# Layer 1's scores spread by two small DMAs through DRAM in place of two matmuls, with alpha one step later

## What was changed

Si is copied in single precision to a column in SBUF. The sync engine stores the column to a row of 128 values in DRAM (128 elements of 4 bytes), waits for it to land, and reads the row back onto all 128 partitions (64 KB). ScalarE's lk reads that tile in place of the bank. The two matmuls, the scaled identity, and the split of si go. Alpha and all behind it run one step later: MIX1 is 5 in place of 4, with a new stage SELF1 = 4 for the copy of the 512-wide product out of b_xw1, and every later lag is one higher. sj and s1 get three buffers in place of two. On all engines the stages stand in another order within a step (most of the full diff is such reordering, left out here). The core of it:

```diff
-MIX1 = 4
-RES1 = 5
-TURN2 = 6
-L2 = 6
-DOT2 = 7
-V2 = 8
-GATE2 = 9
-TURN3 = 10
-L3 = 10
-DOT3 = 11
-GATE3 = 13
-STAT3 = 14
-OUT = 19
+SPREAD = 3
+SELF1 = 4
+MIX1 = 5
+RES1 = 6
+TURN2 = 7
+L2 = 7
+DOT2 = 8
+V2 = 9
+GATE2 = 10
+TURN3 = 11
+L3 = 11
+DOT3 = 12
+GATE3 = 14
+STAT3 = 15
+OUT = 20
...
-HI3 = 4
+HI3 = 5
 MEAN_V2 = 2
 M2 = 3
 MEAN3 = 4
 BIAS_SUM = 1
 SCORES = 0
-LO1 = 1
+LO1 = 2
 SCORES_LO = 2
-BIAS = 3
-SUM_QK2 = 2
+BIAS = 2
+SUM_QK2 = 1
 CENTRE_V2 = 3
...
+SJ = 3
+S1 = 3
...
+    si_row = [nc.dram_tensor(f"si_row{r}", (P,), F32, kind="Internal").ap() for r in range(2)]
...
-        ident_s = sb("ident_s", [P, P], F16)
...
-        si = sb("si", [P, 2, 2], F16)
-        sj = sb("sj", [P, 2, 1])
+        si = sb("si", [P, 4])
+        si_rows = sb("si_rows", [P, 2, P])
+        sj = sb("sj", [P, SJ, 1])
...
-        s1 = sb("s1", [P, 2, 2 * D])
+        s1 = sb("s1", [P, S1, 2 * D])
...
+                if (g := at(s, SPREAD)) is not None:
+
+                    sp.wait_ge(si_done, g + 1)
+                    if g >= 2:
+                        sp.wait_ge(si_spread[g % 2], 16 * (g // 2))
+                    sp.dma_start(si_row[g % 2].rearrange("(p o) -> p o", o=1), si[:, g % 4:g % 4 + 1])\
+                        .then_inc(si_stored[g % 2], 16)
+                    sp.wait_ge(si_stored[g % 2], 16 * (g // 2 + 1))
+                    wait(sp, lk_done, g - 1)
+                    sp.dma_start(si_rows[:, g % 2, :], si_row[g % 2].partition_broadcast(P))\
+                        .then_inc(si_spread[g % 2], 16)
+                if s >= 0 and s // QUAD + 3 < NQ:
+                    q = s // QUAD
+                    if s % QUAD == 0:
+
+                        wait(sp, res_done[0], q * QUAD)
+                        load_xt((q + 3) * QUAD, (q + 4) * QUAD, xt_loaded[(q + 3) % 4])
                     if s % QUAD == 1:
                         load_adj(q + 3)
-                    if s % QUAD == 0:
-
-                        wait(sp, res_done[0], q * QUAD)
...
                 if (g := at(s, MIX1)) is not None:
+                    act.wait_ge(si_spread[g % 2], 16 * (g // 2 + 1))
+                    act.wait_ge(sij_done, g + 1)
+                    sc.activation(lk[:, g % 2, :], si_rows[:, g % 2, :], ACT.Prelu, bias=sj[:, g % SJ, :],
+                                  alpha=SLOPE).then_inc(lk_done, 1)
+                if (g := at(s, SELF1)) is not None:
                     act.wait_ge(xwa_done, g + 1)
-                    wait(act, res_done[1], g - 1)
-                    sc.activation(s1[:, g % 2, :], b_xw1[:], ACT.Copy, scale=1.0 / SCALE).then_inc(s1_done, 1)
+                    wait(act, res_done[1], g + 1 - S1)
+                    sc.activation(s1[:, g % S1, :], b_xw1[:], ACT.Copy, scale=1.0 / SCALE).then_inc(s1_done, 1)
+                if (g := at(s, MIX1)) is not None:
+                    act.wait_ge(lk_done, g + 1)
+                    wait(act, alpha_done, g - 1)
...
-                if (g := at(s, MIX1)) is not None:
-                    act.wait_ge(spread_done, g + 1)
-                    sc.activation(lk[:, g % 2, :], b_y1[:, D + 2:D + 2 + P], ACT.Prelu, bias=sj[:, g % 2, :],
-                                  alpha=SLOPE).then_inc(lk_done, 1)
-                    act.wait_ge(lk_done, g + 1)
-                    wait(act, alpha_done, g - 1)
-                    sc.activation(ex[:, g % 2, :], lk[:, g % 2, :], ACT.Exp, scale=1.0 / PROD).then_inc(ex_done, 1)
...
-                if (g := at(s, L1)) is not None:
-                    r = g % 2
-                    dve.wait_ge(y1_done, g + 1)
-                    wait(dve, spread_done, g - 1)
-                    v.tensor_scalar(si[:, r, 0:1], b_y1[:, D:D + 1], 1.0 / SCALE, None, ALU.mult).then_inc(si_hi, 1)
...
-                if (g := at(s, L1)) is not None:
-                    r = g % 2
-                    wait(dve, lk_done, g - 1)
-                    if g == 0:
-                        dve.wait_ge(score_ready, 2)
-                    v.tensor_tensor(sj[:, r, :], b_y1[:, D + 1:D + 2], score_c[:], ALU.add)
-                    dve.wait_ge(si_hi, g + 1)
-                    v.scalar_tensor_tensor(out=si[:, r, 1:2], in0=b_y1[:, D:D + 1], scalar=1.0 / SCALE,
-                                           in1=si[:, r, 0:1], op0=ALU.mult, op1=ALU.subtract).then_inc(si_lo, 1)
...
+                if (g := at(s, L1)) is not None:
+                    dve.wait_ge(y1_done, g + 1)
+                    wait(dve, lk_done, g + 1 - SJ)
+                    if g == 0:
+                        dve.wait_ge(score_ready, 2)
+                    if g >= 4:
+                        dve.wait_ge(si_stored[g % 2], 16 * (g // 2 - 1))
+                    v.tensor_copy(si[:, g % 4:g % 4 + 1], b_y1[:, D:D + 1]).then_inc(si_done, 1)
...
+                if (g := at(s, L1)) is not None:
+                    v.tensor_tensor(sj[:, g % SJ, :], b_y1[:, D + 1:D + 2], score_c[:], ALU.add).then_inc(sij_done, 1)
...
-                if (g := at(s, MIX1)) is not None:
-                    pe.wait_ge(si_lo, g + 1)
-                    if g == 0:
-                        pe.wait_ge(scaled_ident, 1)
-                    for h in range(2):
-                        m = mm(b_y1[:, D + 2:D + 2 + P], si[:, g % 2, h:h + 1].to_broadcast([P, P]), ident_s[:],
-                               start=False, stop=(h == 1), skip_group_check=True)
-                    m.then_inc(spread_done, 1)
...
-                    wait(pe, lk_done, g)
+                    wait(pe, y1_done, g)
+                    wait(pe, sij_done, g)
```

More of the change, by code:

```diff
@@ L267, in gnn_stack @@
         y1_done = sem("y1_done")
-        si_hi = sem("si_hi")
-        si_lo = sem("si_lo")
-        spread_done = sem("spread_done")
+        si_done = sem("si_done")
+        sij_done = sem("sij_done")
+        si_stored = [sem(f"si_stored{r}") for r in range(2)]
+        si_spread = [sem(f"si_spread{r}") for r in range(2)]
         lk_done = sem("lk_done")
@@ L365, in _ @@
                         load_xt((q + 3) * QUAD, (q + 4) * QUAD, xt_loaded[(q + 3) % 4])
+                    if s % QUAD == 1:
+                        load_adj(q + 3)
             sp.wait_ge(stored, 16 * (G // 2))
@@ L409, in _ @@
                     gp.tensor_tensor(rstd[:, 1:5, t], veps[:, 1:5, t], minus_half[:], ALU.pow).then_inc(rstd_done, 1)
+                if (g := at(s, RES1)) is not None:
+                    pool.wait_ge(relu1_done, g + 1)
+                    gp.tensor_tensor(x[:, g, :], x[:, g, :], s1[:, g % S1, 0:D], ALU.add).then_inc(res_done[1], 1)
+                if (g := at(s, SELF1)) is not None:
+                    if g == 0:
+                        pool.wait_ge(bias_ready, 1)
+                    pool.wait_ge(s1_done, g + 1)
+                    gp.tensor_tensor(s1[:, g % S1, 0:D], s1[:, g % S1, 0:D], bias1[:], ALU.add).then_inc(biased_done, 1)
+                if (g := at(s, RES1)) is not None:
+                    pool.wait_ge(hi2_done, g + 1)
+                    gp.tensor_tensor(nat2[:, g % NAT2, 1, :], x[:, g, :], nat2[:, g % NAT2, 0, :], ALU.subtract)\
+                        .then_inc(lo2_done, 1)
                 if (g := at(s, L0)) is not None:
@@ L477, in _ @@
                                   scale=X_SCALE).then_inc(xt0_hi, 1)
+                if (g := at(s, RES1)) is not None:
+                    act.wait_ge(h1_done, g + 1)
+                    sc.activation(s1[:, g % S1, 0:D], s1[:, g % S1, 0:D], ACT.Relu).then_inc(relu1_done, 1)
+                if (g := at(s, TURN2)) is not None:
+                    act.wait_ge(turn2_done, g + 1)
+                    wait(act, v_done[2], g + 1 - XT2)
+                    sc.activation(xt2[:, g % XT2, :, :].rearrange("p c n -> p (c n)"), b_turn2[:], ACT.Copy)\
+                        .then_inc(xt2_done, 1)
+                if s == HI1:
+                    act.wait_ge(w1_loaded, 32)
+                    sc.activation(w1[0][:, :, 0:3 * D], wk_f, ACT.Copy,
+                                  scale=SCALE).then_inc(w1_hi, 1)
+                if (g := at(s, TURN3)) is not None:
+                    act.wait_ge(turn3_done, g + 1)
+                    wait(act, v_done[3], g + 1 - XT3)
+                    sc.activation(xt3[:, g % XT3, 0:C, :].rearrange("p c n -> p (c n)"), b_l3[:, TURN:TURN + D], ACT.Copy)\
+                        .then_inc(hi3_done, 1)
                 if (g := at(s, L0)) is not None:
@@ L482, in _ @@
                         .then_inc(s0_done, 1)
[L483 to L487, removed]
+                if (g := at(s, L2)) is not None:
+                    act.wait_ge(ms2_done, g + 1)
+                    wait(act, ax_done, g - 1)
+                    sc.activation(ams[:, g % 2, 0, :], adj[:, g, :], ACT.Copy, scale=ms2[:, g:g + 1]).then_inc(ams_hi, 1)
                 if s == HI2:
@@ L494, in _ @@
                     sc.activation(w2[0][:], w2_f, ACT.Copy, scale=SCALE).then_inc(w2_hi, 1)
+                if s == HI3:
+                    act.wait_ge(w3_centred, 2)
```

(171 more changed lines are left out.)

81 lines of the change are left out of this document (3 added, 78 removed).

## What the kernel has to compute

```python
Xw = X @ Wv + bv
sj = Xw @ aw[:d, 0]
si = Xw @ aw[d:, 0]
e = leaky_relu(sj[:, None, :] + si[:, :, None] + ab[0], negative_slope=0.2)
alpha_matrix = A * exp(e)
transition = alpha_matrix / (sum(alpha_matrix, axis=-1, keepdims=True) + 1e-12)
H, Xk = 0, X
for k in range(3):
    H = H + Xk @ Wk[k] + bk[k]
    Xk = einsum('bij,bjd->bid', transition, Xk)
return relu(H)
```

## The kernel as it stood

| | |
|---|---|
| median of 3 runs | 595.55 us (595.01 to 597.35) |
| the profiled execution's own time | 594.73 us |
| its span | 592.8 us, TensorE granted 0.994 of its full clock |
| TensorE matmul busy (PE) | 560.8 us, 95% |
| VectorE busy (DVE) | 498.6 us, 84% |
| ScalarE busy (ACT) | 432.4 us, 73% |
| GpSimd busy (POOL) | 288.9 us, 49% |
| chain that ended last | PE 89%, DVE 5%, ACT 2%, issue 2% |
| the spreading matmuls | 128, the first at 33.5 us and the last at 551.2 us |

### Its profile

The page is one execution under the profiler, slowest core; times in us unless marked ns, Lnnn a source line. Parts: engine busy times, 40 slices in busy tenths (PEclk is TensorE's granted clock), DMA queues, the critical chain, the costliest instruction groups (busy, mean ns, idle before and its releaser), DMA issues.

```text
span 592.8 us, 14345 instructions
## 1 busy us (share of the span) xinstructions
PE 560.8 (95%) x4150; PEld 411.6 (69%) x4150; DVE 498.6 (84%) x2246; ACT 432.4 (73%) x1163; POOL 288.9 (49%) x412
## 2 busy tenths in 40 slices
PE   4799999999999999999999999999999999999873
PEld 1356667777777777777777777777777777777652
DVE  3968788898898889988988888889888898888774
ACT  3367777767877787777777877777778777777644
POOL 1446555544554455445544554455445544554423
PEclk9999999999999999999999999999999999999997
DMA  8620202020210212121111212121000000000012
GB/s 331 264 90 1 91 1 91 1 91 2 70 33 24 74 54 72 55 72 55 30 43 55 73 55 71 55 72 34 22 19 19 20 19 20 20 19 20 19 37 89
DMA packets 16972, 33.85 MB, mean 57 GB/s; under 512 B 1536, under 2 KB 9984, under 8 KB 16768
## 3 DMA queue, kind: packets, MB, share of 16 engines
q1 hardware_dynamic: 16752, 32.41, 16.5%
q10 hardware_dynamic: 144, 0.52, 0.3%
HBM read 24.54 MB, written 8.39 MB: 56 GB/s over the span
## 4 chain that ended last, share of the span: by engine, by line
PE 89%; DVE 5%; ACT 2%; issue 2%; DMA 1%; POOL 1%; POOLq 0%; DVEq 0%; ACTq 0%
PE bank L775 61%; PE bank L860 5%; PE bank L845 4%; PE bank L901 4%; PE bank L833 3%; PE bank L819 3%; PE bank L799 2%; PE bank L810 2%; PE bank L825 2%; PE bank L794 1%; DVE x L562 1%; DMA x<-in_w 1%; PE bank L898 1%; POOL x L415 0%; DVE bst L548 0%
## 5 line engine op out<-in xcount | busy, mean ns | idle before, releaser
L775 PE MATMUL bank<-w_hi,xt 128*128 128x256 f16 (+3 forms) x1792 | 397.6, 297 | 15.9 <-DVE xt L644 9.2
L775 PE MATMUL bank<-w_lo,xt 128*128 128x256 f16 (+3 forms) x896 | 263.1, 297 | 0.0
L775 PEld LDWEIGHTS bank<-w_hi,xt 128*128 128x128 f16 x1792 | 173.9, 100 | 81.6 <-issue 12.5
L415 POOL TENSOR_TENSOR x<-x,s 128x256 f32<-128x256 f32 x64 | 46.6, 729 | 191.7 <-ACT s L501 191.7
L775 PEld LDWEIGHTS bank<-w_lo,xt 128*128 128x128 f16 x896 | 88.0, 98 | 42.1 <-issue 1.4
L548 DVE BATCH_NORM_STATS2 bst<-x 128x6 f32<-128x256 f32 x256 | 106.2, 415 | 2.7 <-POOL x L415 1.7
L409 POOL TENSOR_TENSOR rstd<-veps,minus_half 128x4 f32<-128x4 f32 x78 | 80.8, 1036 | 23.6 <-DVE veps L741 16.9
L501 ACT ACTIVATE s<-s 128x256 f32<-128x256 f32 x64 | 26.7, 417 | 71.9 <-DVE s L665 71.9
L562 DVE SCALAR_TENSOR_TENSOR x<-bank,pcol,x 128x256 f32<-128x256 f32 x128 | 60.8, 479 | 6.1 <-PE bank L775 0.3
L481 ACT ACTIVATE s<-bank 128x512 f32<-128x512 f32 x64 | 38.2, 597 | 32.0 <-PE bank L775 31.9
L418 POOL TENSOR_TENSOR nat<-x,nat 128x256 f16<-128x256 f32 x64 | 42.9, 671 | 37.3 <-ACT nat L523 37.3
(11 more groups left out here) (107 smaller groups left out, 1078.3 us busy)
## 6 DMA issues: line engine op xcount, KB each, us to landing
x<-in_x SPq DMA_DIRECT2D x16, 512.0 KB, 4.7
out_x<-x SPq DMA_DIRECT2D x32, 256.0 KB, 2.3
xt_f<-in_x_t SPq DMA_DIRECT2D x15, 512.0 KB, 4.3
adj<-in_adj_t SPq DMA_DIRECT2D x16, 256.0 KB, 4.4
adj<-in_w SPq DMA_DIRECT2D x1, 1024.0 KB, 9.3
x<-in_rows SPq DMA_DIRECT2D x1, 768.5 KB, 7.5
x<-in_w ACTq DMA_DIRECT2D x1, 512.0 KB, 4.4
xt_f<-in_x_t SPq DMA_DIRECT2D x2, 256.0 KB, 4.8
```

What stands on the lines that cost most here:

```text
L415: gp.tensor_tensor(x[:, g, :], x[:, g, :], s0[:, g % 2, 0:D], ALU.add).then_inc(res_done[0], 1)
L775: m = mm(dst, left(a), right(b), start=first and n == 0, stop=last and n == 2, skip_group_check=True)
```

## Measured

Change in run time: +29.9%.

| | before | after |
|---|---|---|
| median | 595.39 us (6 runs) | 776.0 us (6 runs, 769.21 to 787.87) |
| ratio after / before | | 1.299, 95% interval 1.294 to 1.304 |
| span of the profiled execution | 592.8 us | 785.7 us |
| mean granted TensorE clock | 0.994 | 0.889 |
| matmul busy (PE) | 560.8 us | 621.6 us |

The kernel became 30% slower. Two of the six runs of after were slowed (786.05 and 787.87 us): the ratio leaves them out, and the profiled execution is the longer of them, so totals of that trace are about 1.5% above the median.

A forecast was written before the change was run, and what follows sets the result against it. The prediction took TensorE to bound the kernel where the change acts: 595.5 us, less 7.0 for the removed matmuls, plus 2.0 for one more pipeline step, gives 590.5 us, with a range of 586.5 to 597.

The forecast's parts named there:

- TensorE bounds the kernel: Between 240 and 360 us TensorE is busy for all 120 us, VectorE for 107 and ScalarE for 94.
- the two spreading matmuls per graph: On TensorE, removing the two 128-column matmuls that spread si saves 0.11 us per graph, 7.0 us for 64 pairs.
- The pipeline's extra step: One more ramp step costs about 1 us in the tail and 1 us for start and short tail steps, 2 together.
- The smallest transfer with a known latency: The 256 KB store lands in 2.3 us; the two added DMAs per graph were estimated at twice that, 4.6 us.
- About 4 us of slack: Between scores ready and ScalarE's use lies a whole 8.64 us step, leaving about 4 us beyond the 4.6 us round trip.
- A 512 KB load in the same queue: Issued behind the read back, it takes 4.3 us, delays the next store by about 1 us and stalls nothing.
- The strongest way to the other side: Round trip behind a load, 8.9 us, exceeds the 8.64 us step; ScalarE stalls, about 622 us; slower by over 0.5%: 0.13.

## Looking back

### Why the prediction was wrong

The forecast was 590.5 us, within 586.5 to 597; measured were 776.0 us, against 595.4 before.

- **TensorE bounds the kernel, and the two spreading matmuls per graph are worth 0.11 us, 7.0 us in all: right.** With both DMAs left out and all else as changed, the kernel took 587.9 us, 7.55 us less than before, and TensorE was busy for all 120 us from 240 to 360.
- **The pipeline's extra step costs 1 us in the tail, and 1 us more at the start and in the short tail steps: about right in sum, though not shown where.** Without both DMAs nothing is left for it: 595.4 - 7.0 = 588.4 us against 587.9 measured, with 589.7 at the upper end of the interval. With the DMAs kept and their round trip short, the kernel took 590.4 and 590.8 us, 2.5 to 2.9 us more.
- **The smallest transfer with a known latency, the 256 KB output store, lands in 2.3 us, and as an estimate the round trip is twice that, 4.6 us: this step failed, and it decides the outcome.** A latency of long contiguous rows was carried over to 128 writes of 4 bytes packed into 512 bytes. The store took 8.2 us at the median (6.9 at least) and the read back onto all partitions 4.5, together 12.7 us.
- **About 4 us of slack lie between the round trip and ScalarE's leaky relu (lk): right in kind, about 1 us too much.** From the issue of the store to lk it was not the whole step of 8.64 us: where nothing waited, 7.2 and 8.0 us passed in turn (for one, the store was issued at 205.13 us and lk began at 212.31 us). Where the round trip was 4.4 us (4 bytes per partition but 512 bytes apart: 1.4 + 3.0 us), ScalarE waited for the read back once, for 2.3 us, and the kernel took 590.4 us, what had been forecast. At 12.7 us the slack was gone, and ScalarE waited at lk for 180.0 us, 53 times. The loss of 2.9 us per graph is less than the 12.7 us lie above 7.2 to 8.0, as part of the round trip then passes while ScalarE still waits for the graph ahead: one store was issued at 293.17 us, 2.6 us before the preceding graph's lk at 295.76, where with a fast store it comes 0.7 us behind it at the median.
- **A 512 KB load in the same queue delays the next store by about 1 us and stalls nothing: about right.** In the run with the values apart, where the loads go through the same queue, the store took 1.4 us at the median and 2.8 at most, the read back 3.0 and 4.3.
- **The strongest way to the other side, a load's 4.3 us added to the round trip at a cost of 32 us: the wrong suspect.** With only the read back kept for each graph, among all the loads, it landed in 2.9 us and was waited for only once, at the start, behind two packed stores of 7 us each. That side did name the place, ScalarE held at lk with the copy that frees TensorE's bank behind it, but not the store as the cause, and gave 622 us for 776.

The main cause of the measured outcome: the store of 128 4-byte values, one from each partition, into the same 512 bytes of DRAM. Placing the same values 512 bytes apart, with as many DMAs, packets and waits per graph, brought its latency from 8.2 to 1.4 us and the time from 776.0 to 590.4 us, in one run. That kernel shows what the store costs and is no repair: its read back takes 512 bytes in one piece, as before, and so gets one value of the graph and not 128. The chain from the store is: store late, read back late, lk late, the copy behind lk late, TensorE's bank b_xw1 not free, TensorE idle (129.0 us at that one place). Idle gaps came with a lower granted clock (0.889 over the span in place of 0.994), and half-precision matmuls took 317 ns on average in place of 297. Beside the run without both DMAs (span 587.8 us, clock 0.982) the profiled execution of the change is 198 us longer: TensorE idles 164 us in place of 37, and the same 4,022 matmuls are busy 621.6 us in place of 551.0. So about 127 us are gaps and 71 us longer busy time; both went away together when the store was fast (clock 1.00 from 120 to 480 us).

Most of the loss is latency rather than work: with alpha one more step later, each graph's read back issued behind the next graph's store, and the packed store kept, 627.3 us were left. The remaining 37 us over 590.4, in which that extra step is contained, were not separated: 512 KB loads then landed in 11.6 us in place of 5.0, the sync engine waited 382.9 us for a read back to land before it could store again, and ScalarE still waited 49.6 us for read backs.

### What to carry to other kernels

The latency of a DMA is not set by its bytes: before a transfer goes into a loop's dependence, price it by one of the same shape, partition by partition and address by address, and if no row has that shape, let the range of the forecast hold a price several times that of the nearest row. Values that go one per partition to DRAM are stored fast when they lie apart, here 512 bytes, but whoever reads them all has to gather them again, and the price of that read is still to be measured; no kernel here did it. And where an engine waits in order, look at what stands behind the wait: the copy behind lk, not alpha itself, stopped TensorE.

### What the runs showed of the hardware that was not expected

- A store of 128 x 4 bytes from 128 partitions took 8.2 us when packed into 512 bytes of DRAM, 1.4 us with each value 512 bytes from the next, and 1.5 us as 128 x 512 bytes (64 KB). Whether a smaller distance is enough was not tried.
- The packed store does not keep the DMA engines at work: in one followed packet by packet, its 144 packets lie within 0.2 us, as with the values apart. Over all 64 stores 5.6 us pass at the median from the last packet to the issue of the read back that waits for the landing (3.6 to 7.3), in place of 0.4 with the values apart.
- A packed store goes with late landings around it, though it moves 512 bytes. Where transfers were issued right behind it, 512 KB loads landed in 11.6 us in place of 5.0, and the DMA engines' busy share between 240 and 360 us was 0.48 in place of 0.23. In the change four output stores, issued 1.0 to 3.3 us ahead of a packed store between 200 and 300 us, landed in 10.3 us at the median; with the values apart output stores took 3.2.
- The broadcast read of 512 bytes onto 128 partitions landed in 2.9 to 3.0 us in the runs without a packed store in the loop and in 4.5 us where each was issued behind a landed packed store. Why it is slower there stays open.
- The Trainium skill, "DMA: Bandwidth & Descriptors", section "Latency and other measured facts", gives about 0.8 us as the least round trip of a DMA with DRAM. The fastest store here, 1.4 us, does not go below it.
